# Feed-forward chunks in pairs: up, up, down, down instead of up, down

## The chip, the cores and the metric

The kernel runs on all 8 cores of one Trainium2 chip. Each core computes 512 of the 4096 output rows and repeats the work that needs all rows. The time is that of the slowest core, in device microseconds (us). A core has TensorE (PE, matmuls; PEld is its weight load), VectorE (DVE), ScalarE (ACT), GpSimd (POOL) and SyncE (SP, which issues the DMAs).

## The reference, cut to what matters

Four residual blocks follow one another: a graph block, a feed-forward block for the better-scored half of the rows, a second graph block, and a mixture of experts. The change touches the second one.

```
u = x + gnn0(layernorm(x))                 # 4096 x 128, every core computes all rows
z = layernorm(u)
w = z @ wr + br                            # router score of each row
h = gelu(z @ w1 + b1)                      # 128 -> 512
y = (h @ w2 + b2) * w                      # 512 -> 128
x = u + where(row is among the best N/2 - 1 by w, z + y, z)
```

The later blocks need `layernorm(x)` of every row, so each core runs the feed-forward block over all 4096 rows.

## The kernel before

**Chunks.** The 4096 rows are `NC` = 8 chunks of `CW` = 512. For the graph block (`main1`), TensorE runs f32r matmuls over chunk after chunk; from there until the second graph block (`neighbours`) comes the feed-forward stage, some 60 us, in which this change lies. All order is written out by hand: one instruction stream for each engine, with counting semaphores between them.

**One chunk f of the stage.** `turn(f)` (PE, 4 transposes, L1280) puts the normed chunk into bank 5. ACT's `ffn_in(f)` copies it twice (L593 `zT`, L594 `zp`, the high part) and POOL's `zp_low(f)` (L474) subtracts to get the low part. `ffn_up(f, k)` (PE) makes hidden block k, k = 0 to 3, out of three f32r matmuls (L1225 to L1227) into bank `UP[k]`, with `UP = (2, 3, 6, 7)`. ACT's `ffn_hidden(f)` (L603) applies gelu to the four blocks. `ffn_down(f, k)` (PE, L1303, an f32 matmul that the profile shows as two records) adds block k into bank 0. ACT's `ffn_evac(f)` (L610) moves the sum to `yT`, `ffn_turn(f)` (PE, L1312) transposes it into bank 4, ACT's `ffn_scale(f)` (L618) multiplies by the row's score into `VM`, and POOL's `with_ffn(f)` (L483) adds the residual into `outt` (f even) or `x3` (f odd; "x" in the profile). `hidden(f)` and `parts(f)` have two buffers, by the parity of f.

**Order before.** PE runs up(f), `turn(f + 2)`, down(f - 1), and after the second block of up(f) `ffn_turn(f - 2)`. Each up or down block is followed by a *place*, counted 0 to 63.

**The search.** At the same time DVE finds the N/2 - 1 best rows by a radix search over the scores. Ten times it makes a partial count (L1053, L1054, L1017; the search step after it is L1057, L1058, L1059) and has PE sum it over the partitions (`count(n)`, L1348 to L1353). PE runs `count(n)` at place 16 + 4n, DVE stops until it is done. The first one follows the last chunk's norm and router score (L857 to L887) and the keys (L1005 to L1008). With the tenth count asked for, DVE runs a Newton reciprocal root over all chunks' variances (`newton`, L792 to L794, 128x48), ranks the ties (L1078 to L1090), and then selects chunk by chunk (`select`, L1103), with the moments of the last four chunks' `with_ffn` results and two more Newton runs between (`late_norm`). ACT turns each selected chunk into the normed `VM` (L697, L699) and PE's `neighbours(i)` (L1402) consumes it.

**POOL.** Its stream in the stage is nothing but the eight `zp_low` and eight `with_ffn`, each a 128x512 subtraction or addition whose operands all lie in SBUF.

```
            for f in range(NC):
                if f + 2 < NC:
                    zp_low(f + 2)
                if f >= 2:
                    with_ffn(f - 2)
```

Of the kernel before, what the change touches and what calls it, by code (L numbers as in the profile page):

```python
# [23 lines left out]
def build_program(nc, adj_tiles, x_in, x2_in, wpack_in, rows_in, moe_w1_in, moe_w2_in, sens_dram, parts_dram, out, cols, first_cols, rows):  # L24
# [14 lines left out]
    NC = N // CW  # L39
# [6 lines left out]
    HB = 4  # L46
# [32 lines left out]
    with ctx:  # L79
# [3 lines left out]
        def sem(name):  # L83
            return ctx.enter_context(nc.semaphore(name))
# [105 lines left out]
        def hidden(f):  # L190
            return hT2 if f % 2 else hT

        def parts(f):
            return zp2 if f % 2 else zp
# [19 lines left out]
        def xa(f):  # L214

            return x3 if f % 2 else outt

        bank = [ctx.enter_context(nc.psum_tensor(f"bank{i}", [P, 512], f32)) for i in range(8)]
        UP = (2, 3, 6, 7)
        COUNT, TURN, YTURN = 1, 5, 4  # L220

        def down_bank(f):
            return bank[5 if f == NC - 1 else 0]

        def own_half(e):

# [5 lines left out]
        def W(name):  # L232
            a, b = cols[name]
            return wp[:, a:b]
# [34 lines left out]
        up_done, h_ready, down_done = sem("up_done"), sem("h_ready"), sem("down_done")  # L269
        yT_ready, yt_done, y_ready, xa_ready, xa_used = sem("yT_ready"), sem("yt_done"), sem("y_ready"), sem("xa_ready"), sem("xa_used")  # L270
        upw_ready, zphi_ready, zplo_ready = sem("upw_ready"), sem("zphi_ready"), sem("zplo_ready")
# [127 lines left out]
        def _(pool):  # L399
# [70 lines left out]
            def zp_low(f):  # L470

                pool.wait_ge(zT_ready, f + 1)
                pool.wait_ge(zphi_ready, f + 1)
                pool.tensor_tensor(parts(f)[1][:, :], zT[:, :], parts(f)[0][:, :].bitcast(f32), ALU.subtract).then_inc(zplo_ready, 1)  # L474

            def with_ffn(f):

                pool.wait_ge(u_ready, NC)
                pool.wait_ge(y_ready, CT * (f + 1))
                if f >= 2:  # L480

                    pool.wait_ge(xa_used, CT * (f - 1))
                pool.tensor_tensor(xa(f)[:, :, :], XU[:, f * CT:(f + 1) * CT, :], VM[:, f * CT:(f + 1) * CT, :], ALU.add).then_inc(xa_ready, 1)  # L483
# [17 lines left out]
            zp_low(0)  # L501
            zp_low(1)
            pool.wait_ge(unit_done, ALL1)
            for f in range(NC):
                if f + 2 < NC:
                    zp_low(f + 2)
                if f >= 2:
                    with_ffn(f - 2)
            with_ffn(NC - 2)
            with_ffn(NC - 1)  # L510

# [31 lines left out]
        def _(act):  # L543
# [40 lines left out]
            def ffn_in(f):  # L584

                act.wait_ge(zT_done, f + 1)
                if f:

                    act.wait_ge(zplo_ready, f)
                if f >= 2:  # L590

                    act.wait_ge(up_done, HB * (f - 1))
                act.activation(zT[:, :], bank[TURN][:, :], ACT.Copy).then_inc(zT_ready, 1)  # L593
                act.activation(parts(f)[0][:, :], bank[TURN][:, :], ACT.Copy).then_inc(zphi_ready, 1)  # L594

            def ffn_hidden(f):
                for k in range(HB):
                    a = cols["ffn_b1"][0] + k
                    act.wait_ge(up_done, HB * f + k + 1)
                    if f >= 2:  # L600

                        act.wait_ge(down_done, HB * (f - 2) + k + 1)
                    act.activation(hidden(f)[:, k, :], bank[UP[k]][:, :], ACT.Gelu_apprx_tanh, bias=wp[:, a:a + 1]).then_inc(h_ready, 1)  # L603

            def ffn_evac(f):
                act.wait_ge(down_done, HB * (f + 1))
                if f:

                    act.wait_ge(yt_done, f)
                act.activation(yT, down_bank(f)[:, :], ACT.Identity, bias=W("ffn_b2")).then_inc(yT_ready, 1)  # L610

            def ffn_scale(f):

                act.wait_ge(yt_done, f + 1)
                act.wait_ge(w_ready, f + 1)
                for k in range(CT):
                    t = f * CT + k
                    act.activation(VM[:, t, :], bank[YTURN][:, k * D:(k + 1) * D], ACT.Copy, scale=wtok[:, t:t + 1]).then_inc(y_ready, 1)  # L618
# [59 lines left out]

            act.wait_ge(unit_done, ALL1)
            ffn_in(1)  # L680
            for f in range(NC):
                ffn_hidden(f)
                if f + 2 < NC:
                    ffn_in(f + 2)
                if f:
                    ffn_evac(f - 1)
                    ffn_scale(f - 1)


            for i in range(NC):  # L690
# [531 lines left out]
        def _(pe):  # L1222
            def split3(dst, whi, wlo, mhi, mlo, start, stop):

                pe.matmul(dst, whi, mhi, start=start, stop=False)  # L1225
                pe.matmul(dst, whi, mlo, start=False, stop=False)  # L1226
                return pe.matmul(dst, wlo, mhi, start=False, stop=stop)  # L1227
# [25 lines left out]
            def last_layer(i, b):  # L1253

                if i:
                    pe.wait_ge(m_ready, 6 * NC - 6 + 3 * (1 - b) + i)
                else:
                    pe.wait_ge(ax_evac, 2 - b)
                    pe.wait_ge(w0_scaled, 2)
                pe.matmul(bank[(1, 3)[b]][:, :], gnnw[b][i], ms[:, b, :], start=True, stop=True).then_inc(lay_done, 1)  # L1260
# [13 lines left out]
            def turn(f):  # L1274
                pe.wait_ge(z1_ready, CT * (f + 1))
                if f:

                    pe.wait_ge(zphi_ready, f)
                for t in range(CT):
                    last = pe.transpose(bank[TURN][:, t * P:(t + 1) * P], VM[:, f * CT + t, :], ident[:, :])  # L1280
                last.then_inc(zT_done, 1)

            def ffn_up(f, k):
                pe.wait_ge(zplo_ready, f + 1)
                if f:

                    pe.wait_ge(h_ready, HB * (f - 1) + k + 1)
                else:

                    pe.wait_ge(m_ready, 6 * NC - 3)  # L1290
                w = slice(k * P, (k + 1) * P)
                split3(bank[UP[k]][:, :], upw[0][:, w], upw[1][:, w], parts(f)[0][:, :], parts(f)[1][:, :], True, True).then_inc(up_done, 1)

            def ffn_down(f, k):
                pe.wait_ge(h_ready, HB * f + k + 1)
                if k == 0 and 0 < f < NC - 1:

                    pe.wait_ge(yT_ready, f)
                if k == 0 and f == NC - 1:

                    pe.wait_ge(zphi_ready, f + 1)
                a = cols["ffn_w2"][0] + k * D
                pe.matmul(down_bank(f)[:, :], wp1[:, a:a + D], hidden(f)[:, k, :], start=k == 0, stop=k == HB - 1).then_inc(down_done, 1)  # L1303

            def ffn_turn(f):
                pe.wait_ge(yT_ready, f + 1)

                pe.wait_ge(merge_read, NC)
                if f:
                    pe.wait_ge(y_ready, CT * f)  # L1310
                for t in range(CT):
                    last = pe.transpose(bank[YTURN][:, t * P:(t + 1) * P], yT[:, t * P:(t + 1) * P], ident[:, :])  # L1312
                last.then_inc(yt_done, 1)
# [46 lines left out]
            place = 0  # L1360

            def between(place):
                if place in LAYERS_AT:
                    last_layer(LAYERS_AT[place], 0)
                if place == MERGE_AT:
                    merge(NC, (0,)).then_inc(merge_done, 1)
                if place in COUNT_AT:
                    count(COUNT_AT[place])
                return place + 1
# [1 line left out]
            turn(1)  # L1371
            merge(NC, (1,))
            last_layer(0, 0)
            for f in range(NC):
                for k in range(HB):
                    ffn_up(f, k)
                    place = between(place)
                    if k == 1 and f >= 2:
                        ffn_turn(f - 2)
                if f + 2 < NC:  # L1380
                    turn(f + 2)
                if f:
                    for k in range(HB):
                        ffn_down(f - 1, k)
                        place = between(place)
            for k in range(HB):
                ffn_down(NC - 1, k)
                place = between(place)
                if k == 1:
                    ffn_turn(NC - 2)  # L1390
            for n in range(10):
                if COUNT_FROM + COUNT_STEP * n >= place:
                    count(n)
# [228 lines left out]
```

## Time and profile before

| | |
|---|---|
| time, median of 3 runs | 576.3 us (575.44 to 577.03) |
| the profiled execution's own time | 577.37 us |
| its span on the slowest core (core 0) | 575.7 us (other cores 571.7 to 573.1) |
| PE busy in the span | 546.9 us (95%) |
| DVE, ACT, POOL busy | 419.8, 349.2, 178.1 us |
| last graph chunk of the first block ends, feed-forward stage starts | about 422 us |
| last down block ends, `neighbours` starts | about 485 us |
| second graph block's last chunk can start | 505.2 us |

The 1.7 us between span and time lie around the first and the last instruction. In the stage the chain of work that ends last jumps between PE and DVE, because each of the ten counts ties them together. How long a step lasts is read from the timeline; who waits is read from the idle time in brackets behind a row, with its releaser.

### The profile page before, as it was taken

How to read it: one execution, taken by the hardware profiler on the slowest of the kernel's cores; microseconds unless marked ns; L12 is line 12 of the kernel's file. 1: busy time of each engine (PE TensorE's matmuls, PEld its weight loads, DVE VectorE, ACT ScalarE, POOL GpSimd, SP SyncE). 2: the span in 40 equal slices, each digit the busy share in tenths (PEclk: the TensorE clock that was granted, in tenths of full speed). 3: DMA queues.
4: the chain of work that ended last, by engine and by line, in shares of the span. 5: the costliest groups of instructions: out<-in, count | busy, mean ns of one | idle time of the engine just before them, and what ended most of it. 6: DMA issues, size and time to landing. Idle time of an engine off the chain costs nothing.

```text
span 575.7 us, 7130 instructions; the slowest of 8 cores (571.7 to 575.7 us)
## 1 busy us (share of the span) xinstructions
PE 546.9 (95%) x2461; PEld 438.0 (76%) x2461; DVE 419.8 (73%) x793; ACT 349.2 (61%) x513; POOL 178.1 (31%) x171
## 2 busy tenths in 40 slices
PE   2688989999999999999999999999999999999997
PEld 2476868888888888888888888888865666887785
DVE  3374966687768869777886966667659788938896
ACT  4567657568657657865765763455336766637663
POOL 4677940022031002203120220341203331306784
PEclk9979989999999999999999999999999999999999
DMA  8966867759986887997899697897049701930000
GB/s 213 353 187 219 245 230 223 237 184 308 286 275 248 269 288 194 302 293 234 272 294 277 214 307 227 214 272 242 4 149 313 268 1 36 281 124 1 2 1 18
DMA packets 36868, 119.53 MB, mean 208 GB/s; under 512 B 3936, under 2 KB 4704, under 8 KB 36704
## 3 DMA queue, kind: packets, MB, share of 16 engines
q1 hardware_dynamic: 36832, 119.08, 66.7%
q8 instruction: 19, 0.31, 0.2%
q14 instruction: 17, 0.14, 0.1%
HBM read 102.03 MB, written 17.04 MB: 207 GB/s over the span
## 4 chain that ended last, share of the span: by engine, by line
PE 74%; DVE 12%; POOL 6%; ACT 3%; DMA 2%; issue 2%; SPq 1%; DVEq 0%; ACTq 0%; POOLq 0%
PE bank L1225 22%; PE bank L1227 21%; PE bank L1226 21%; PE bank L1270 3%; PE bank L1303 2%; DMA raw<-adj_tiles_dram 2%; PE bank L1402 2%; DVE XU L1103 1%; ACT hT L557 1%; POOL gparts L458 1%; ACT ahi L567 1%; DVE rs_y L794 1%; POOL gparts L462 1%; PE bank L1260 1%; DVE hfull L1148 1%
## 5 line engine op out<-in xcount | busy, mean ns | idle before, releaser
L827 DVE TENSOR_TENSOR alo<-raw,ahi 128x1024 fp32r<-128x1024 f32 x128 | 167.6, 1316 | 106.6 <-ACT ahi L567 105.7
L1225 PE MATMUL bank<-ahi,xhi 128*128 128x512 f32 x512 | 204.9, 400 | 18.6 <-DVE alo L827 17.8
L567 ACT ACTIVATE ahi<-raw 128x1024 fp32r<-128x1024 f32 x128 | 134.9, 1058 | 129.4 <-PE bank L1227 117.2
L1226 PE MATMUL bank<-alo,xhi 128*128 128x512 f32 x512 | 201.8, 394 | 0.0
L1227 PE MATMUL bank<-ahi,xlo 128*128 128x512 f32 x512 | 201.2, 393 | 0.0
L1225 PEld LDWEIGHTS bank<-ahi,xhi 128*128 128x128 f32 x512 | 97.5, 190 | 41.8 <-DVE alo L827 19.5
L1226 PEld LDWEIGHTS bank<-alo,xhi 128*128 128x128 f32 x512 | 97.7, 191 | 20.8 <-issue 0.7
L1227 PEld LDWEIGHTS bank<-ahi,xlo 128*128 128x128 f32 x512 | 97.5, 190 | 21.0
L491 POOL TENSOR_TENSOR phi<-stage,cp 128x512 fp32r<-128x512 f32 x16 | 20.7, 1291 | 116.3 <-DMA stage<-moe_w_dram 116.3
L467 POOL TENSOR_SCALAR rs_v<-mv 128x4 f32<-128x4 f32 x7 | 2.5, 358 | 155.1 <-DVE mv L866 155.1
L539 POOL TENSOR_TENSOR hlo<-hfull,hhi 128x512 fp32r<-128x512 f32 (+1 forms) x24 | 31.6, 1345 | 12.3 <-ACT hhi L739 12.2
L1402 PE MATMUL bank<-wt,VM 128*128 128x256 f32 x128 | 28.6, 380 | 1.3 <-ACT VM L699 1.3
L1303 PE MATMUL bank<-hT,wp 128*128 128x512 f32 x64 | 29.5, 599 | 0.0
L493 POOL TENSOR_TENSOR plo<-stage,phi 128x512 fp32r<-128x512 f32 x16 | 27.9, 1743 | 1.3
L636 ACT ACTIVATE ms<-bank,wp 128x512 f32<-128x512 f32 x42 | 27.6, 674 | 1.1 <-PE bank L1227 1.1
L1402 PEld LDWEIGHTS bank<-wt,VM 128*128 128x128 f32 x128 | 23.9, 190 | 5.3 <-issue 2.3
L844 DVE SCALAR_TENSOR_TENSOR sens<-sens 128x1024 f32<-128x1024 f32 x16 | 25.1, 1570 | 0.0
L850 DVE SCALAR_TENSOR_TENSOR sens<-sens 128x1024 f32<-128x1024 f32 x16 | 25.1, 1567 | 0.0
L474 POOL TENSOR_TENSOR zp<-zT,zp 128x512 fp32r<-128x512 f32 x8 | 11.0, 1379 | 43.2 <-ACT zp L594 43.2
L914 DVE TENSOR_TENSOR mparts<-ms,mparts 128x512 fp32r<-128x512 f32 x28 | 22.1, 829 | 0.0
L603 ACT ACTIVATE hT<-bank,wp 128x512 f32<-128x512 f32 x32 | 19.9, 711 | 3.5 <-PE bank L1227 3.4
L557 ACT ACTIVATE hT<-XU,nmr,rs_y 128x128 f32<-128x128 f32 x32 | 13.1, 482 | 10.6 <-POOL nmr L426 10.6
(231 smaller groups left out, 805.2 us busy)
## 6 DMA issues: line engine op xcount, KB each, us to landing
raw<-adj_tiles_dram SPq DMA_DIRECT2D x128, 512.0 KB, 5.9
sens<-adj_tiles_dram SPq DMA_DIRECT2D x16, 512.0 KB, 7.4
sens_dram<-sens SPq DMA_DIRECT2D x16, 512.0 KB, 7.0
wt<-sens_dram SPq DMA_DIRECT2D x8, 1024.0 KB, 12.0
stage<-moe_w_dram SPq DMA_DIRECT2D x16, 256.0 KB, 6.3
parts_dram<-phi SPq DMA_DIRECT2D x16, 256.0 KB, 6.2
parts_dram<-plo SPq DMA_DIRECT2D x16, 256.0 KB, 6.8
w1hi<-parts_dram SPq DMA_DIRECT2D x4, 512.0 KB, 21.5
```

The lines of the kernel that those rows point to most:

```text
L493: pool.tensor_tensor(lo, src, hi.bitcast(f32), ALU.subtract).then_inc(wlo_ready, 1)
L539: pool.tensor_tensor(hlo[e % 2][:, k, h], hfull[e % 2][:, k, h], hhi[e % 2][:, k, h].bitcast(f32), ALU.subtract).then_inc(hlo_ready, 1)
L567: act.activation(ahi[n % R1][:, :], raw[n % A1][:, :], ACT.Copy).then_inc(hi_ready, 1)
L636: act.activation(ms[:, b, :], bank[2 + b][:, :], ACT.Relu, bias=wp[:, a:a + 1]).then_inc(m_ready, 1)
L827: dve.tensor_tensor(alo[n % R1][:, :], raw[n % A1][:, :], ahi[n % R1][:, :].bitcast(f32), ALU.subtract).then_inc(lo_ready, 1)
L844: dve.scalar_tensor_tensor(out=sens[s][:, :], in0=sens[s][:, :], scalar=1.0, in1=sens[s][:, :], op0=ALU.is_lt, op1=ALU.mult).then_inc(msk_ ...
L850: dve.scalar_tensor_tensor(out=sens[s][:, :], in0=sens[s][:, :], scalar=2.0, in1=sens[s][:, :], op0=ALU.subtract, op1=ALU.mult).then_inc(q ...
L1225: pe.matmul(dst, whi, mhi, start=start, stop=False)
L1226: pe.matmul(dst, whi, mlo, start=False, stop=False)
L1227: return pe.matmul(dst, wlo, mhi, start=False, stop=stop)
L1303: pe.matmul(down_bank(f)[:, :], wp1[:, a:a + D], hidden(f)[:, k, :], start=k == 0, stop=k == HB - 1).then_inc(down_done, 1)
L1402: last = pe.matmul(bank[(2, 0)[h]][:, HALF[h]], VM[:, i * CT + t, :], wt[i][:, t, HALF[h]], start=i == 0 and t == 0, stop=i == NC - 1 and ...
```

## The change

PE, ACT and POOL handle chunks f and f + 1 together. PE runs eight up blocks (four of f, four of f + 1), then four down blocks of f and four of f + 1. `turn(f + 2)` and `turn(f + 3)` stand before the first and the second group of down blocks. The even chunk's down sum stays in bank 0, the odd one's goes to bank 7 (`UP[3]`), which makes two waits necessary: the first down block of an odd chunk waits until all its four gelus have read their banks, and the last up block of the next even chunk waits until bank 7 has been evacuated. `ffn_turn(f)` of an even chunk stands after the second down block of f + 1, that of an odd chunk after the second up block of the next even one. ACT and POOL are reordered to match. The places of the counts keep their numbers, and thus some counts now follow another kind of block.

```diff
         def down_bank(f):
-            return bank[5 if f == NC - 1 else 0]
+            return bank[UP[HB - 1] if f % 2 else 0]
...
-            for f in range(NC):
-                if f + 2 < NC:
-                    zp_low(f + 2)
-                if f >= 2:
-                    with_ffn(f - 2)
+            for f in range(2, NC, 2):
+                zp_low(f)
+                zp_low(f + 1)
+                with_ffn(f - 2)
+                with_ffn(f - 1)
             with_ffn(NC - 2)
             with_ffn(NC - 1)
...
-            for f in range(NC):
+            for f in range(0, NC, 2):
                 ffn_hidden(f)
+                if f:
+                    ffn_scale(f - 1)
+                ffn_hidden(f + 1)
                 if f + 2 < NC:
                     ffn_in(f + 2)
-                if f:
-                    ffn_evac(f - 1)
-                    ffn_scale(f - 1)
+                ffn_evac(f)
+                if f + 3 < NC:
+                    ffn_in(f + 3)
+                ffn_scale(f)
+                if f + 2 < NC:
+                    ffn_evac(f + 1)
...
+                if k == HB - 1 and f % 2 == 0 and f:
+
+                    pe.wait_ge(yT_ready, f)
...
-                if k == 0 and 0 < f < NC - 1:
-
-                    pe.wait_ge(yT_ready, f)
-                if k == 0 and f == NC - 1:
-
-                    pe.wait_ge(zphi_ready, f + 1)
+                if k == 0 and f % 2 == 0 and f:
+
+                    pe.wait_ge(yT_ready, f - 1)
+                if k == 0 and f % 2:
+
+                    pe.wait_ge(h_ready, HB * (f + 1))
...
-            for f in range(NC):
+            for f in range(0, NC, 2):
                 for k in range(HB):
                     ffn_up(f, k)
                     place = between(place)
-                    if k == 1 and f >= 2:
-                        ffn_turn(f - 2)
+                    if k == 1 and f:
+                        ffn_turn(f - 1)
+                for k in range(HB):
+                    ffn_up(f + 1, k)
+                    place = between(place)
                 if f + 2 < NC:
                     turn(f + 2)
-                if f:
-                    for k in range(HB):
-                        ffn_down(f - 1, k)
-                        place = between(place)
-            for k in range(HB):
-                ffn_down(NC - 1, k)
-                place = between(place)
-                if k == 1:
-                    ffn_turn(NC - 2)
+                for k in range(HB):
+                    ffn_down(f, k)
+                    place = between(place)
+                if f + 3 < NC:
+                    turn(f + 3)
+                for k in range(HB):
+                    ffn_down(f + 1, k)
+                    place = between(place)
+                    if k == 1:
+                        ffn_turn(f)
```

POOL before, from the last graph chunk to the end of the stage. `zp` rows are `zp_low` (chunks 0 to 4 in the first row), `outt` and `x` rows are `with_ffn` of an even and of an odd chunk.

```order
L474 TENSOR_TENSOR zp<-zT,zp 128x512 x5
L483 TENSOR_TENSOR outt<-XU,VM 128x512
L474 TENSOR_TENSOR zp<-zT,zp 128x512
L483 TENSOR_TENSOR x<-XU,VM 128x512
L474 TENSOR_TENSOR zp<-zT,zp 128x512
L483 TENSOR_TENSOR outt<-XU,VM 128x512
L474 TENSOR_TENSOR zp<-zT,zp 128x512
L483 TENSOR_TENSOR x<-XU,VM 128x512
```

The same place of POOL's stream now:

```order
L474 TENSOR_TENSOR zp<-zT,zp 128x512 x4
L483 TENSOR_TENSOR outt<-XU,VM 128x512
L483 TENSOR_TENSOR x<-XU,VM 128x512
L474 TENSOR_TENSOR zp<-zT,zp 128x512 x2
L483 TENSOR_TENSOR outt<-XU,VM 128x512
L483 TENSOR_TENSOR x<-XU,VM 128x512
L474 TENSOR_TENSOR zp<-zT,zp 128x512 x2
```

The low parts of chunks 4 and 6 now stand behind the residual additions of chunks 1 and 3, and each of the sixteen steps is released by another moment of ACT's stream.

PE before, from the count at place 40 (the seventh) to that at place 44 (the eighth): `hT,wp` rows are down blocks, `zp,upw` rows three to an up block, `ident,VM` a `turn`.

```order
L1350 MATMUL bank<-cnt,ones 128x15
L1303 MATMUL bank<-hT,wp 128x512 x3
L1225 MATMUL bank<-zp,upw 128x512
L1226 MATMUL bank<-zp,upw 128x512
L1227 MATMUL bank<-zp,upw 128x512
L1350 MATMUL bank<-cnt,ones 128x15
```

PE now, between the same two counts:

```order
L1359 MATMUL bank<-cnt,ones 128x15
L1312 MATMUL bank<-hT,wp 128x512 x3
L1286 MATMUL bank<-ident,VM 128x128 x4
L1312 MATMUL bank<-hT,wp 128x512
L1359 MATMUL bank<-cnt,ones 128x15
```

The eighth count stood behind an up block of chunk 6 and now stands behind a down block of chunk 5.

## Rows read from the trace of the kernel before

**Rows 1.** Busy time by engine in one stretch, with granted clock and DMA.
```profile
core 0: us, PE busy (x) PEld busy (x) DVE busy (x) ACT busy (x) POOL busy (x), PEclk, DMA share, GB/s
442.50:485.00 42.50, 42.49 (x161) 24.70 (x160) 35.60 (x132) 27.46 (x62) 13.37 (x10) 1.00 0.35 114
```

**Rows 2.** The chain that ended last, in order of time: start, length, what.
```profile
448.56 0.44 PE bank L1280 x4
449.00 0.86 PE bank L1303 x2
...
480.67 3.75 DVE XU L1103 x14
...
504.64 0.39 ACT VM L699
505.17 3.69 PE bank L1402 x16
```

**Rows 3.** Timeline of PE: start, length, what, idle before it and releaser.
```profile
429.45 1.13 PE L1270 MATMUL bank<-wp,ms 128*128 128x128 f32 x8 [0.24 <-DVE ms L959]
...
431.55 0.40 PE L1225 MATMUL bank<-zp,upw 128*128 128x512 f32 x1
...
432.24 0.39 PE L1225 MATMUL bank<-zp,upw 128*128 128x512 f32 x1
...
442.35 0.18 PE L1350 MATMUL bank<-cnt,ones 128*128 128x15 bf16 x1 [0.20 <-DVE cnt L1017]
...
467.76 0.18 PE L1350 MATMUL bank<-cnt,ones 128*128 128x15 bf16 x1
...
505.17 3.69 PE L1402 MATMUL bank<-wt,VM 128*128 128x256 f32 x16 [1.26 <-ACT VM L699]
```

**Rows 4.** Timeline of POOL in the stage.
```profile
432.31 1.31 POOL L474 TENSOR_TENSOR zp<-zT,zp 128x512 fp32r<-128x512 f32 x1 [7.14 <-ACT zp L594]
435.61 1.28 POOL L474 TENSOR_TENSOR zp<-zT,zp 128x512 fp32r<-128x512 f32 x1 [1.99 <-ACT zp L594]
...
467.71 1.29 POOL L483 TENSOR_TENSOR x<-XU,VM 128x512 f32<-128x512 f32 x1
...
477.60 1.27 POOL L483 TENSOR_TENSOR x<-XU,VM 128x512 f32<-128x512 f32 x1 [5.83 <-ACT VM L618]
...
490.51 1.31 POOL L483 TENSOR_TENSOR x<-XU,VM 128x512 f32<-128x512 f32 x1 [3.87 <-ACT VM L618]
```

**Rows 5.** Timeline of DVE in the stage.
```profile
432.73 0.91 DVE L785 TENSOR_SCALAR rs_v<-mv 128x4 f32<-128x4 f32 x1
...
434.08 0.16 DVE L792 SCALAR_TENSOR_TENSOR rs_t<-rs_y 128x4 f32<-128x4 f32 x1
...
435.66 1.25 DVE L794 SCALAR_TENSOR_TENSOR rs_y<-rs_t,rs_y 128x4 f32<-128x4 f32 x1
...
439.73 0.18 DVE L1005 TENSOR_SCALAR keyt<-wtok 128x32 int32<-128x32 int32 x1
...
468.46 0.55 DVE L1059 SCALAR_TENSOR_TENSOR Tlo<-digit,Tlo 128x1 f32<-128x1 f32 x1
...
470.01 0.66 DVE L1017 TENSOR_REDUCE cnt<-ms 128x15 bf16<-128x480 f32 x1
...
474.68 0.20 DVE L792 SCALAR_TENSOR_TENSOR rs_t<-rs_y 128x48 f32<-128x48 f32 x1
...
477.39 0.16 DVE L1078 TENSOR_SCALAR kleft<-bank 128x1 f32<-128x1 f32 x1
...
478.10 0.24 DVE L1084 SCALAR_TENSOR_TENSOR rank<-rw,equals,bank 128x32 f32<-128x32 f32 x1
478.37 0.52 DVE L1086 TENSOR_TENSOR kleft<-kleft,late_equals 128x1 f32<-128x1 f32 x1
...
490.71 1.12 DVE L794 SCALAR_TENSOR_TENSOR rs_y<-rs_t,rs_y 128x12 f32<-128x12 f32 x1
```

**Rows 6.** Timeline of ACT: copies in, evacuation, scaling.
```profile
434.87 0.60 ACT L594 ACTIVATE zp<-bank 128x512 fp32r<-128x512 f32 x1
437.68 0.69 ACT L610 ACTIVATE z<-bank,wp 128x512 f32<-128x512 f32 x1 [2.21 <-PE bank L1303]
439.49 1.15 ACT L618 ACTIVATE VM<-bank,wtok 128x128 f32<-128x128 f32 x4 [1.13 <-PE bank L1312]
```

## The prediction

> **What bounds the kernel now.** First the busy table of the stage: from 442.5 to 485 us PE is busy 42.49 of 42.50 us at a granted clock of 1.00 [rows 1]. There is no idle time on PE that a better order of up and down blocks could fill. Then the timeline of PE for unit prices: two up blocks in a row start 0.69 apart (431.55 and 432.24) [rows 3], a down block is 0.86 and a turn 0.44 [rows 2]. No price depends on what stood before, so switching between up and down costs nothing that pairing could save.
>
> Next, who ends last behind the stage. `neighbours` of the last chunk starts at 505.17 after PE has waited 1.26 us for ACT's last normed tile [rows 3], and the chain reaches that tile through DVE's selects (480.67) and ACT's 504.64 [rows 2]. So the end is set by DVE's search, and PE has 1.26 us to spare at that point. The search is tied to PE by the counts: the first one found PE waiting 0.20 us for DVE (442.35) [rows 3]. The last that holds DVE back is the eighth (467.76) [rows 3]. After it DVE runs to its tenth request and into the Newton run at 474.68 [rows 5] on its own; the ninth and tenth answers come before it needs them.
>
> Last, the odd lengths on DVE. A 128x4 step lasts 0.16, but one at 432.73 lasts 0.91 and one at 435.66 lasts 1.25 [rows 5]. Both end with a POOL step: 432.31 + 1.31 = 433.62 against 432.73 + 0.91 = 433.64, and 435.61 + 1.28 = 436.89 against 436.91 [rows 4, 5]. The same holds at 468.46 (0.55, POOL until 469.00), 478.37 (0.52, until 478.87) and 490.71 (1.12, until 491.82) [rows 4, 5]. A step that reads PSUM, at 478.10 in the middle of POOL's step, takes its 0.24 unhindered [rows 4, 5]. So a DVE step with all operands in SBUF that meets a POOL step is **held** to its end, and what a moved POOL step costs depends on what DVE does at that moment.
>
> **The change part by part.** No work is added: PE, ACT and POOL do the same blocks. The sum is the shift of DVE's chain from before to after, made on the profiled execution (577.37 us, 1.1 over the median of 576.3).
>
> *PE's order.* From the end of the merge (429.45 + 1.13 = 430.58 [rows 3]) to the first count PE now runs up(1), turn, down(0), turn, down(1) with one `ffn_turn`, and one block of up(2): 5 up blocks 3.45, 8 down blocks 6.88, three turns 1.32 = 11.65, arrival 442.2. Before it ran 8 up, 5 down, 4 turns = 11.58. At the eighth count the order has traded one up block for a down block: +0.86 - 0.69 = **+0.17**, on the path.
>
> *The new waits of PE.* The evacuation (0.69 [rows 6]) of an odd chunk starts when its down ends, and `ffn_turn` of it comes two up blocks later (1.38): 0.7 us of margin. Bank 7 is needed four blocks later, with more. The four gelus of the odd chunk are done over 2 us before its down. Nothing is queued behind these waits that would run late: **0**. If the cover were gone, each of the three pair boundaries would stall PE, and so all counts behind it.
>
> *POOL step 1, `zp_low(2)`.* ACT now does all gelus of chunk 1 first. up(1) ends at 430.58 + 2.76 = 433.3, gelu +0.7, `ffn_in(2)` about 1.1, POOL at 435.2. The step at 432.73 is free and gains 0.75, but POOL now falls into the four tiles of the norm that used to follow 436.91, and holds them. DVE stands at about 437.5 at the end of the norm instead of 438.1.
>
> *POOL step 2, `zp_low(3)`.* down(0) ends at 437.2, evacuation, `ffn_in(3)`: POOL from 439.05 to 440.34. DVE reaches the keys (L1005, 439.73 before [rows 5]) at 439.1 and is held to 440.36. From the end of that step to the first count is 442.35 - 439.91 = 2.44 [rows 3, 5]: PE can count at 442.80 against 442.35, **+0.45**. PE, there at 442.2, waits 0.6. Bounds: 0 (if the four key steps slip by before POOL starts) to +0.7.
>
> *POOL steps 3 and 4, `with_ffn(0)`, `with_ffn(1)`.* The first is released when DVE has finished the state of chunk 8, just after the first count, and holds L1059: the second count is asked for at about 446.4, PE is there at 446.3. With the 0.18 of a count that was waited for, **+0.28** (0 to 0.4). The second one (447.5 to 448.8) lies over L1054, and the third count comes **+0.1** late (0 to 0.2). From there to the eighth count DVE has over 0.4 us to spare each time.
>
> *`zp_low(7)`.* POOL starts after down(4), an evacuation (0.69), two copies and a gap: 1.9 us after the end of down(4). The eighth count comes 1.3 after it (a turn, a down block). So POOL starts 0.55 to 0.6 after the count, and L1059 stands 0.52 behind it (467.94, 468.46 [rows 3, 5]). The hold takes the rest of the search step: from count to L1017 about 2.55 instead of 2.07 (467.94 to 470.01 [rows 3, 5]), **+0.5** (+0.2 to +0.75). A small hold (0.13) on the moments after it goes: **-0.13**.
>
> *`with_ffn(5)`.* ACT can scale chunk 5 only between the gelus of chunks 6 and 7: after the last block of up(6), a gelu and the scaling (1.15 [rows 6]), so POOL starts 1.2 us after PE reaches the tenth count, at 477.3. Newton runs from 474.68 + 1.45 = 476.1 to 478.8 (2.71 before, to 477.39 [rows 5]). It is held for about 1.1 us, where before the same POOL step (477.60) caught only L1086 for 0.35 [rows 4, 5]: **+0.7**. Bounds: -0.35, if 128x48 steps are not held (no row shows one wholly inside a POOL step), to +0.95.
>
> *`with_ffn(7)`.* It follows PE's shift (+1.0), DVE's chain shifts by over 2, so POOL catches the second Newton run earlier: **+0.2** (0 to 0.3). `with_ffn(6)` waits for DVE's moments as before and moves with it.
>
> Sum: 0.17 + 0.45 + 0.28 + 0.1 + 0.5 - 0.13 + 0.7 + 0.2 = **+2.3 us**. PE reaches the last `neighbours` about 1 us later itself and still waits, for longer. 577.37 + 2.3 = 579.7 for such an execution, and 576.3 + 2.3 = **578.6** for the median.
>
> A rule beside this. The Trainium skill (SBUF — State Buffer, section Who interferes with whom) says that GpSimd and a VectorE instruction with two SBUF inputs or in a two-port mode lock each other out of a shared port pair for a whole instruction. By it the 128x48 Newton steps are held as the narrow ones are, and the sum stays 2.3; without it the term of `with_ffn(5)` would be -0.35 and the sum 1.25.
>
> **Rivals.** *The holds miss (not slower).* The mechanism is one place: POOL's `with_ffn(5)` against Newton, with `zp_low(3)` and `zp_low(7)` beside. It decides if ACT releases them more than 1.2 us earlier, before Newton begins, or if key and search steps slip by. Then only PE's order and crumbs are left, +0.2 to +0.6: 576.3 + 0.2 = 576.5. For it: before, the steps that collided cost little, since counts had slack. Against it: each release follows from ACT rows, and POOL has to start somewhere in DVE's nearly gapless run after the eighth count.
>
> *The holds miss everywhere (faster).* The old ones go too: 0.39 at 468.46, 0.35 at 478.37, 0.95 at 490.71 [rows 5], and the first count no longer waits (0.15): 0.17 - 1.84 = -1.7, 574.6. A rule points the same way. The Trainium skill (Perfetto Trace Analysis, section Matmul Optimizations) wants matmuls back-to-back in batches since the engine's power follows its use, and pairing makes longer batches. The granted clock is 1.00 over the stage [rows 1], so the trace leaves it nothing to give.
>
> *PE stalls at the pair boundaries (slower still).* If ACT is late with the evacuation of the odd chunk by more than the 0.7 us margin, because the scaling of the even one (1.15 [rows 6]) delays it, PE stalls three times, say 0.5 each on top: 578.6 + 1.5 = 580.1. Against it: the scaling starts 1.7 us before the down ends.
>
> *The order isn't what it says:* excluded by the two instruction lists.
>
> **How the numbers follow.** About 0.3% or 1.7 us is what a measurement here can tell from no change, so slower by that means above 578.0. Forecast 0.70, of which three quarters lie above 578.0 (its own range by the term bounds 577.0 to 579.8); holds miss 0.18; faster 0.05; PE stalls 0.07. Slower: 0.70 x 0.77 + 0.07 = 0.61. Same: 0.16 + 0.18 = 0.34. Faster 0.05. The range from 576.3 (most of the first rival) to 579.8 leaves out the faster case and most of the PE stalls.
>
> **What would show it.** In the profile of the changed kernel: PE still without gaps but for 0.6 us before the first count and some 0.2 before the second; POOL's `zp` step over a key step L1005 of about 1.2 us; a search step L1059 or L1053 over 1 us behind the eighth count; one 128x48 Newton step of over 1 us and no long L1086; PE's wait before the last `neighbours` at 2 us or more instead of 1.26. I am wrong if Newton is untouched, if PE idles at up or `ffn_turn` of a new pair, or if the last `neighbours` starts, counted from the merge, less than 1 us later than before.

## The result and the profile after

| | before | changed |
|---|---|---|
| median | 576.27 us (22 runs) | 578.39 us (22 runs) |
| ratio | | 1.0039, 95% interval 1.0026 to 1.0052 |
| the profiled execution's own time | 577.37 us | 581.27 us |
| its span, slowest core | 575.7 us | 579.6 us |
| start of the last merge group, median of cores | 427.0 us | 427.1 us |
| from there to the last chunk's `neighbours`, median of cores | 75.53 us | 77.42 us |
| from the start of that `neighbours` to the end of the span, median of cores | 70.53 us | 70.56 us |

The changed kernel is 2.1 us slower by the medians and 0.39% by the ratio, which leaves out the runs in which the cores of a die showed a lower granted clock; the interval begins at 0.26% and so excludes no change. Every core runs the same stage from the last merge group on, so the cleanest measure is the **stretch** from the start of that group to the start of the last chunk's `neighbours`. It is 75.40 to 75.72 us on the eight cores before and 77.33 to 77.73 after: +1.9 us. The profiled executions differ by more (3.9) because core 6, the slowest of the changed one, reached the merge at 431.54 and core 0, the slowest before, at 429.45 (the other cores between 425.2 and 429.8); these 2.1 us lie ahead of the change.

The busy table of the changed kernel over the same 42.5 us (from 2.3 later; the merge is 2.1 later) answers to [rows 1]:

```profile
core 6: us, PE busy (x) PEld busy (x) DVE busy (x) ACT busy (x) POOL busy (x), PEclk, DMA share, GB/s
444.80:487.30 42.50, 42.27 (x168) 25.67 (x167) 35.15 (x124) 28.65 (x63) 13.68 (x10) 1.00 0.35 109
```

PE is idle 0.23 us in it, where it was 0.01 before: 0.07 at the second count and 0.15 around the tenth. The granted clock is 1.00. The timeline of PE shows its three marks, which answer to [rows 3]:

```profile
431.54 1.13 PE L1276 MATMUL bank<-wp,ms 128*128 128x128 f32 x8 [0.24 <-DVE ms L965]
...
444.69 0.18 PE L1359 MATMUL bank<-cnt,ones 128*128 128x15 bf16 x1 [0.36 <-DVE cnt L1023]
...
509.04 3.26 PE L1415 MATMUL bank<-wt,VM 128*128 128x256 f32 x14 [2.30 <-ACT VM L705]
```

The first count waits longer for DVE, and PE's idle time before the last `neighbours` is 2.30 instead of 1.26 (median of cores 2.11 instead of 1.06). POOL's stream, with the steps that answer to [rows 4] and those between them that met DVE:

```profile
437.31 1.38 POOL L474 TENSOR_TENSOR zp<-zT,zp 128x512 fp32r<-128x512 f32 x1 [10.06 <-ACT zp L594]
441.16 1.27 POOL L474 TENSOR_TENSOR zp<-zT,zp 128x512 fp32r<-128x512 f32 x1 [2.47 <-ACT zp L594]
445.31 1.29 POOL L483 TENSOR_TENSOR outt<-XU,VM 128x512 f32<-128x512 f32 x1 [2.88 <-DVE XU L887]
449.45 1.29 POOL L483 TENSOR_TENSOR x<-XU,VM 128x512 f32<-128x512 f32 x1 [2.86 <-ACT VM L618]
...
471.34 1.29 POOL L474 TENSOR_TENSOR zp<-zT,zp 128x512 fp32r<-128x512 f32 x1 [1.74 <-ACT zp L594]
...
479.17 1.29 POOL L483 TENSOR_TENSOR x<-XU,VM 128x512 f32<-128x512 f32 x1 [4.37 <-ACT VM L618]
```

And DVE's timeline, where each of them has its long step (answering to [rows 5]):

```profile
437.21 2.08 DVE L876 TENSOR_SCALAR VM<-x,mv,rs_y 128x128 f32<-128x128 f32 x4
...
440.97 0.18 DVE L1011 TENSOR_SCALAR keyt<-wtok 128x32 int32<-128x32 int32 x1
441.18 1.29 DVE L1012 TENSOR_TENSOR key<-wtok,keyt 128x32 int32<-128x32 int32 x1
...
445.53 0.17 DVE L1064 TENSOR_REDUCE digit<-thr 128x1 f32<-128x15 f32 x1
445.73 0.88 DVE L1065 SCALAR_TENSOR_TENSOR Thi<-digit,Thi 128x1 f32<-128x1 f32 x1
...
449.54 1.72 DVE L1060 TENSOR_TENSOR ms<-khi,thr 128x480 f32<-128x480 f32 x1
...
471.53 1.13 DVE L1059 TENSOR_SCALAR thr<-steps,Tlo 128x15 f32<-128x15 f32 x1
...
477.98 0.20 DVE L798 SCALAR_TENSOR_TENSOR rs_t<-rs_y 128x48 f32<-128x48 f32 x1
...
479.19 1.34 DVE L800 SCALAR_TENSOR_TENSOR rs_y<-rs_t,rs_y 128x48 f32<-128x48 f32 x1
...
482.82 0.16 DVE L1092 TENSOR_TENSOR kleft<-kleft,late_equals 128x1 f32<-128x1 f32 x1
...
484.23 4.29 DVE L1109 SCALAR_TENSOR_TENSOR XU<-VM,sel,XU 128x128 f32<-128x128 f32 x16
```

Read the two fences side by side: `zp_low(2)` from 437.31 holds the norm's tiles (four of them last 2.08, and 1.12 at 436.94 in the kernel before), `zp_low(3)` from 441.16 holds the key step at 441.18, `with_ffn(0)` from 445.31 holds L1065, `with_ffn(1)` from 449.45 holds L1060, `zp_low(7)` from 471.34 holds L1059, `with_ffn(5)` from 479.17 holds a 128x48 Newton step. L1092, the counterpart of the 0.52 at 478.37 in [rows 5], is free at 0.16. The reduction L1064 lies inside `with_ffn(0)` and keeps its 0.17.

Laid against the start of the merge group (429.45 before, 431.54 after), the path grows so. The marks compare core 0 before with core 6 after, the two slowest; the last column but one has the same section from the medians of all eight cores.

| mark | before | after | growth so far | of this section | the same, medians | forecast |
|---|---|---|---|---|---|---|
| first count starts | 12.90 | 13.15 | +0.25 | +0.25 | +0.24 | +0.45 |
| second count ends | 16.47 | 16.96 | +0.49 | +0.24 | +0.23 | +0.28 |
| eighth count ends | 38.49 | 39.26 | +0.77 | +0.28 | +0.28 | +0.27 |
| Newton starts | 45.23 | 46.44 | +1.21 | +0.44 | +0.47 | +0.37 |
| select starts | 50.68 | 52.69 | +2.01 | +0.80 | +0.75 | +0.70 |
| select of chunk 4 starts | 63.50 | 65.65 | +2.15 | +0.14 | -0.14 | +0.20 |
| last `neighbours` starts | 75.72 | 77.50 | +1.78 | -0.37 | +0.06 | 0 |

The last two sections differ between the columns because they differ from core to core within each kernel. The last one is 11.83 to 11.85 us long on seven of the eight cores before and on six after, and 12.22 on core 0 before and cores 0 and 2 after. One step of the last Newton run makes the difference. Core 0 before:

```profile
498.61 1.01 DVE L787 TENSOR_SCALAR rs_y<-rs_t 128x4 int32<-128x4 int32 x1
```

and core 6 after:

```profile
502.86 0.54 DVE L793 TENSOR_SCALAR rs_y<-rs_t 128x4 int32<-128x4 int32 x1
```

### The profile page after: what moved, and what is told of

It reads as the page before. It is cut to its first block, busy times and chain, and to the rows that moved or that the text cites. A ratio compares the mean times of both kernels' runs of the same rounds, so it can differ in the third digit from the quotient of the medians.

```text
span 579.6 us, 7130 instructions; the slowest of 8 cores (574.0 to 579.6 us)
## 1 busy us (share of the span) xinstructions
PE 547.3 (94%) x2461; PEld 437.9 (76%) x2461; DVE 420.9 (73%) x793; ACT 350.6 (60%) x513; POOL 183.6 (32%) x171
## 4 chain that ended last, share of the span: by engine, by line
PE 71%; DVE 12%; POOL 7%; ACT 4%; issue 2%; DMA 2%; SPq 0%; POOLq 0%; DVEq 0%; ACTq 0%
PE bank L1231 21%; PE bank L1233 21%; PE bank L1232 21%; PE bank L1276 3%; PE bank L1312 2%; ACT hT L557 2%; PE bank L1415 2%; DMA raw<-adj_tiles_dram 2%; DVE XU L1109 1%; POOL xlo L437 1%; ACT ahi L567 1%; POOL rs_y L424 1%; POOL gparts L458 1%; POOL gparts L462 1%; PE bank L1266 1%
## 5 line engine op out<-in xcount | busy, mean ns | idle before, releaser
L491 POOL TENSOR_TENSOR phi<-stage,cp 128x512 fp32r<-128x512 f32 x16 | 22.9, 1430 | 112.5 <-DMA stage<-moe_w_dram 112.5
L493 POOL TENSOR_TENSOR plo<-stage,phi 128x512 fp32r<-128x512 f32 x16 | 29.9, 1867 | 1.3
L603 ACT ACTIVATE hT<-bank,wp 128x512 f32<-128x512 f32 x32 | 21.1, 703 | 7.2 <-PE bank L1233 6.9
```

The source lines that it names most:

```text
L493: pool.tensor_tensor(lo, src, hi.bitcast(f32), ALU.subtract).then_inc(wlo_ready, 1)
```

## Experiments

All compare the stretch, read on all eight cores of one profiled execution (median; in a kernel the cores differ by some 0.1 us, with single ones up to 0.4 longer), and the time against the kernel before on the same chip, whose median was 576.2 to 576.4 each time. "Short" kernels leave out part of a POOL step's columns, as their expectation says.

**1 and 2. Are POOL's steps the cause, or PE's order?** Both kernels with POOL's steps of the stage cut to a few columns:

```diff
-                pool.tensor_tensor(parts(f)[1][:, :], zT[:, :], parts(f)[0][:, :].bitcast(f32), ALU.subtract).then_inc(zplo_ready, 1)
+                w = CW if f < 2 else 8
+                pool.tensor_tensor(parts(f)[1][:, 0:w], zT[:, 0:w], parts(f)[0][:, 0:w].bitcast(f32), ALU.subtract).then_inc(zplo_ready, 1)
...
-                pool.tensor_tensor(xa(f)[:, :, :], XU[:, f * CT:(f + 1) * CT, :], VM[:, f * CT:(f + 1) * CT, :], ALU.add).then_inc(xa_ready, 1)
+                pool.tensor_tensor(xa(f)[:, :, 0:2], XU[:, f * CT:(f + 1) * CT, 0:2], VM[:, f * CT:(f + 1) * CT, 0:2], ALU.add).then_inc(xa_ready, 1)
```

> The kernel before, in which POOL's fourteen steps of the feed-forward stage (low parts of chunks 2 to 7 and all eight residual additions) cover only 8 columns, or 2 per tile, instead of 512; a memset of outt stands ahead of the stage. The numbers of these rows are then wrong, the instruction order and all waits stay. Measure: from the start of the last merge group on PE to the start of the last chunk's neighbours, 75.5 us before (median of cores), 77.4 changed. Theory (DVE steps are held by POOL steps): the holds of 0.39, 0.13, 0.35 and 0.95 after the eighth count and the 0.15 before the first go; PE had 1.26 to spare, so the stretch ends up bound by PE, 74.1 to 74.3; time -1.3 us. Rival (PE's order and new waits set the time, POOL is off the path): 75.5, time unchanged.

> The same shortening in the changed kernel. Theory: without holds only PE's order is left, and since PE ends last there, the stretch is as long as in the shortened kernel before to within 0.2 us (74.1 to 74.5); against the full changed kernel 3.1 us less. Rival (PE's order, the new bank and its waits cost the 1.9 us): it stays 1.9 us longer than the shortened kernel before, 77.4 or 76.0 if PE is bound.

Measured: stretch 73.73 before, 73.68 changed; times 573.84 (ratio 0.9964, 0.9946 to 0.9982) and 574.13 (0.9956, 0.9931 to 0.9981). PE's timeline of the short changed kernel, core 1:

```profile
424.63 1.13 PE L1278 MATMUL bank<-wp,ms 128*128 128x128 f32 x8 [0.24 <-DVE ms L967]
...
437.25 0.18 PE L1361 MATMUL bank<-cnt,ones 128*128 128x15 bf16 x1
...
497.42 1.05 PE L1425 MATMUL bank<-XU,ident 128*128 128x128 f32 x8
498.31 3.62 PE L1417 MATMUL bank<-wt,VM 128*128 128x256 f32 x16
```

The last `neighbours` follows the residual matmuls without idle time, so the stretch now ends with PE in both. With the same PE order, the same bank 7 and the same new waits, the changed kernel is as fast as the one before once POOL is short. The rival "PE's order, bank or waits cost the time" has fallen. Both are about 0.5 shorter than I expected; in both the first count came sooner than the one step taken off allowed for (12.53 and 12.61 after the merge, against 12.91 before). What PE's order alone adds to DVE's chain, which the stretches could hide here, shows at Newton's start, 44.38 against 44.55: 0.17, the term of the prediction.

**3. `with_ffn(5)` alone**, in the changed kernel:

```diff
+                w = 2 if f == 5 else D
-                pool.tensor_tensor(xa(f)[:, :, :], XU[:, f * CT:(f + 1) * CT, :], VM[:, f * CT:(f + 1) * CT, :], ALU.add).then_inc(xa_ready, 1)
+                pool.tensor_tensor(xa(f)[:, :, 0:w], XU[:, f * CT:(f + 1) * CT, 0:w], VM[:, f * CT:(f + 1) * CT, 0:w], ALU.add).then_inc(xa_ready, 1)
```

> The changed kernel in which only with_ffn(5) covers 2 columns per tile (rows of chunk 5 are wrong). Theory: no 128x48 Newton step is held (one lasted 1.34), select starts about 1.1 us earlier, with_ffn(7) may catch the second Newton run at another place; stretch 76.2 to 76.5 instead of 77.4, time -1.0 us. Rival (POOL is off the path): nothing changes, 77.4.

Measured: stretch 76.32; time 577.19 (1.0009, 0.9994 to 1.0024). Select starts 51.62 after the merge instead of 52.69. The hold of one Newton step is worth 1.1 us to the end of the stretch.

**4. The same step, full, at another moment.**

```diff
                 pool.wait_ge(y_ready, CT * (f + 1))
+                if f == 5:
+                    pool.wait_ge(dve_s, 214)
```

> The changed kernel, nothing left out, with_ffn(5) waits until DVE has finished the big Newton run and its shift (a wait on DVE's own step counter), so that it falls on the steps that read PSUM, as it happened to in the kernel before. Theory: Newton is free, L1086's counterpart is held for about 0.35, so 0.75 us less: 76.6 to 76.8, time -0.75 us. Rival (only the amount of POOL work counts, or POOL is off the path): 77.4. A second rival (the delay of the residual addition itself costs): over 77.4.

Measured: stretch 76.77, select at 51.92; time 576.83 (1.0024, 1.0006 to 1.0041; that interval overlaps the changed kernel's 1.0026 to 1.0052, so the gain is shown by the stretch and not by the time). POOL's step and what DVE does under it (core 4):

```profile
475.07 1.26 POOL L485 TENSOR_TENSOR x<-XU,VM 128x512 f32<-128x512 f32 x1 [6.11 <-DVE kleft L1086]
```

```profile
475.49 0.18 DVE L1091 TENSOR_TENSOR tots<-tots,bank 128x32 f32<-128x32 f32 x1
475.59 0.24 DVE L1092 SCALAR_TENSOR_TENSOR rank<-rw,equals,bank 128x32 f32<-128x32 f32 x1
475.86 0.49 DVE L1094 TENSOR_TENSOR kleft<-kleft,late_equals 128x1 f32<-128x1 f32 x1
```

The steps with an operand in PSUM (`bank`) run through, the first without one is held for 0.3, to the end of POOL's. All of POOL's work is there, made later by a wait, and the stretch is 0.65 us shorter. So it is not the amount of POOL work that counts here, but what DVE does under it.

**5. The reverse, in the kernel before.** Only POOL's moment changes:

```diff
                 pool.wait_ge(y_ready, CT * (f + 1))
+                if f == 5:
+                    pool.wait_ge(nmr_ready, 1)
```

> The kernel before with one wait more and nothing else: POOL's with_ffn(5) waits for DVE's nmr_ready, so it no longer falls on the steps that read PSUM but on the selects (two SBUF inputs each) that follow. PE's and ACT's order, banks and waits are those before. Theory: L1086 is free (-0.35), a select is held for about 1.1, so the last neighbours comes 0.75 to 1.1 us later than 75.5, at 76.3 to 76.6, and time +0.8: about half of the change's loss by one wait on POOL. Rival (only a new PE or ACT order can cost): 75.5, no change or 0.35 less.

Measured: stretch 76.18 (+0.65, a little under the expected 0.75 to 1.1); time 577.19 (1.0018, 0.9997 to 1.0038, so by the time alone not clear of no change). The sixteen selects (core 2) last 5.29 instead of about 4.28:

```profile
479.14 5.29 DVE L1105 SCALAR_TENSOR_TENSOR XU<-VM,sel,XU 128x128 f32<-128x128 f32 x16
```

A third of the change's loss in the stretch appears without any change on PE or ACT.

**6. `zp_low(3)` alone**, in the changed kernel:

```diff
+                w = 8 if f == 3 else CW
-                pool.tensor_tensor(parts(f)[1][:, :], zT[:, :], parts(f)[0][:, :].bitcast(f32), ALU.subtract).then_inc(zplo_ready, 1)
+                pool.tensor_tensor(parts(f)[1][:, 0:w], zT[:, 0:w], parts(f)[0][:, 0:w].bitcast(f32), ALU.subtract).then_inc(zplo_ready, 1)
```

> The changed kernel in which only zp_low(3) covers 8 columns (rows of chunk 3 are wrong). In the changed kernel it runs over the key steps (POOL 9.62 to 10.89 us after the start of the last merge group) and the first count starts 13.16 after that start, against 12.91 before; PE is there at 12.61, by the kernel with all POOL steps short. Theory: without it PE no longer waits, the first count starts at 12.6, and since all later POOL steps are released by PE and ACT, which move with it, the same holds come 0.5 us earlier: stretch 76.8 to 77.0 instead of 77.4, time -0.5 us. Rival (counts behind absorb it, as they have slack): first count at 12.6 but the ninth and the stretch unchanged, 77.4.

Measured: first count at 12.62, as expected. The ninth starts at 41.89 instead of 42.92, and the stretch is 76.34: 1.08 less, twice the 0.54 of the first count and twice what was expected. From the first count to the third it took 6.82 instead of 7.31: DVE, no longer behind, was already inside the 128x480 step when `with_ffn(1)` came, and this time POOL had to wait (its step lasted 1.68). So the waits at the second and third count were largely a consequence of the first. But the time was 578.61 (1.0047, 1.0026 to 1.0068), no better than the changed kernel. Neither theory had that, and it led to the next part.

**7 and 8. What lies behind the stretch.** On seven of the eight cores of that run the part behind the stretch lasted 72.1 to 72.3 instead of 70.5, and on two of eight (0 and 3) in the changed kernel's own profile. PE on core 0 and core 5 of the changed kernel:

```profile
503.77 5.38 PE L1415 MATMUL bank<-wt,VM 128*128 128x256 f32 x16 [2.50 <-ACT VM L705]
```

```profile
503.44 3.69 PE L1415 MATMUL bank<-wt,VM 128*128 128x256 f32 x16 [2.11 <-ACT VM L705]
```

The same sixteen matmuls take 5.38 on one and 3.69 on the other. The stages of core 0 show the granted clock (the last column but two):

```profile
503.00:505.00 2.00, 1.23 (x6) 1.13 (x7) 0.00 (x0) 1.96 (x6) 0.00 (x0) 0.99 0.67 270
505.00:507.00 2.00, 2.00 (x6) 1.55 (x5) 0.00 (x0) 1.20 (x3) 0.00 (x0) 0.50 0.04 14
507.00:509.00 2.00, 2.00 (x8) 1.62 (x7) 0.00 (x0) 0.00 (x0) 0.00 (x0) 0.66 0.00 0
509.00:511.00 2.00, 2.00 (x13) 1.82 (x12) 1.23 (x7) 0.00 (x0) 0.00 (x0) 1.00 0.00 0
```

After PE's idle time the clock falls to 0.50, the level of 1.2 GHz, while PE is already busy again. To test it, three useless matmuls in the idle time:

```diff
             residual_in()
+            for t in range(3):
+                pe.matmul(bank[3][:, HALF[0]], VM[:, t, :], wt[0][:, t, HALF[0]], start=True, stop=True)
```

> The kernel with only zp_low(3) short, and three matmuls more on PE (128x256, f32, about 0.44 each, into the unused bank 3) between the residual matmuls and PE's wait for the last chunk. In the kernel without them the stretch from merge to last neighbours was 1.08 us shorter than in the changed kernel, yet its time was not shorter, and on 7 of 8 cores the part behind the stretch took 72.2 instead of 70.5. Theory (PE's idle time of over 2 us there lets the granted clock fall to 0.5, and the first matmuls after it run at that clock): PE idles 0.8 to 1.2, the part behind is 70.5 on all cores, stretch as before 76.3, time -1.5 us, to about 577.2. Rival (the longer part behind has another cause, such as the DMAs or the shortened step): 72.2 stays on most cores.

> The changed kernel, nothing left out, with the same three matmuls. It has 2 of 8 cores with 72.1 behind the stretch in its profile, the others 70.5. Theory: all eight at 70.5, stretch unchanged at 77.4, time -0.3 to -0.7 us against the changed kernel (578.4): what is left of the loss, 1.5 to 1.9 us, is the stretch. Rival (none of the loss comes from the clock): 578.4.

Measured: with `zp_low(3)` short, PE idles 0.80 to 1.19, all eight cores have 70.5 to 70.6 behind the stretch (76.31), and the time is 576.77 (1.0009, 0.9986 to 1.0032), 1.8 less than without the three matmuls (1.0009 against 1.0047, though the two intervals just overlap). In the changed kernel all eight cores have 70.5 to 70.7 too, but the time is 578.54 (1.0037, 1.0021 to 1.0052), the same as 578.39. So the clock costs 1.65 us on each core where it falls, and this accounts for experiment 6 having gained nothing in time; for the changed kernel's own median it was not visible, and my 0.3 to 0.7 was wrong.

**9. Useful work in that idle time.**

```diff
-    APART = 3
+    APART = 4
```

> The changed kernel with APART = 4: neighbours of chunk 3 runs both halves at once, so its second half (1.76 us of PE work) fills the wait before the last chunk instead of standing behind it. Theory: PE idles 0.3 to 0.7 there, no core's clock falls, stretch 77.4, and behind it the second sum is done 1.76 us earlier, which helps as far as the chain then runs through PE: 68.8 to 70.5 behind, time -0.3 to -2.0 us. Rival (behind the stretch DVE's chain sets the time): 70.5.

Measured: PE idles 0.35 to 0.73, stretch 77.36, behind it 69.47 instead of 70.56; time 576.91 (1.0019, 1.0004 to 1.0034), 1.5 below the changed kernel's median; the intervals overlap. By the part behind the stretch, PE's idle time was worth 1.1 us when useful work filled it, where three empty matmuls left that part at 70.5.

**10 and 11. The holds that both kernels have.** Before the last chunk can be selected, POOL's `place_ones` (for the experts) lay over the last Newton run. It can wait:

```diff
                 pool.wait_ge(xa_used, T)
+                pool.wait_ge(z2_ready, T)
...
-            for half, buf in enumerate((outt, x3)):
-                act.wait_ge(ones_placed, half + 1)
-                act.activation(pick[:, half * E // 2:(half + 1) * E // 2, :], buf[:, :, :], ACT.Copy).then_inc(pick_ready, 1)
...
             first_half(1)
+            for half, buf in enumerate((outt, x3)):
+                act.wait_ge(ones_placed, half + 1)
+                act.activation(pick[:, half * E // 2:(half + 1) * E // 2, :], buf[:, :, :], ACT.Copy).then_inc(pick_ready, 1)
             experts_in(1)
```

> The kernel before with place_ones (POOL's memsets and selects for the expert masks) waiting until ACT has normed all tiles, and ACT's two copies of them placed behind first_half(1). Before, these POOL steps lay over the last chunk's Newton run, whose steps lasted 0.53, 1.01, 0.54, 0.55 instead of 0.17. Theory: that run is 1.5 to 2.0 us shorter and the end is set by PE, which waited 1.06 to 1.26: the stretch 74.4 to 74.6 instead of 75.5, time -1.0 us. Rival (these holds are not on the path, or the moved work hurts the experts): no gain, or a loss behind the stretch.

> The same move of place_ones in the changed kernel. Theory: DVE's chain loses some 1.6 to 2.0 us, PE waited 2.1 to 2.5: 75.5 to 75.9 instead of 77.4, time -1.7 us against the changed kernel, about equal to the kernel before. Rival: no gain.

Measured: in the kernel before, stretch 74.34 and time 574.56 (0.9973, 0.9956 to 0.9990), the fastest version that leaves nothing out. In the changed one 75.78 and 575.87 (0.9993, 0.9973 to 1.0013). In the kernel with the move, one step of the last Newton run:

```profile
496.02 0.17 DVE L786 TENSOR_SCALAR rs_v<-mv 128x4 f32<-128x4 f32 x1
```

and the same step in the changed kernel without it:

```profile
502.08 0.54 DVE L791 TENSOR_SCALAR rs_v<-mv 128x4 f32<-128x4 f32 x1
```

## Why the prediction came out, point by point

**Time and direction.** 578.6 forecast, 578.39 measured, slower; +2.3 against +2.1. In the stretch, which is what the sum adds up, it is +1.9. The sum was 0.4 too large, and that the time came closer than this is chance: its interval reaches from +1.5 to +3.0. The forecast's own range was said to follow from the bounds of the terms; added up, these give 576.2 to 579.6 and not 577.0 to 579.8.

**PE has nothing to gain, the new waits cost nothing.** Shown by the two short kernels: equal stretches, and in the changed one no idle time on PE from merge to last `neighbours` but at counts.

**PE's order, +0.17.** Shown at Newton's start in the same two kernels.

**`zp_low(3)`, +0.45.** The mechanism is right and the term was mis-sized: the first count moved by 0.25. POOL started where I had it (9.62 after the merge group; 439.05 in the old count of time is 9.60), but DVE was there earlier than I had it, at 9.43 and not at 9.65. So the first key step had just ended (440.97 + 0.18 = 441.15, POOL at 441.16) and the second was held (1.29): a step of 0.2 had slipped by. That possibility stood in the bounds.

**`with_ffn(0)` and `with_ffn(1)`, +0.28 and +0.1.** Measured 0.24 for the section of the first, and 0.28, with PE's order in it, for the next six counts. But experiment 6 shows that these terms are not of their own: take the first hold away and most of them go. I added them as if independent.

**`zp_low(7)`, +0.5 - 0.13.** 0.44 measured for the section. Of the two steps that I had named, the second was held (L1059 in the changed kernel, L1053 before), as POOL came 0.54 after the count.

**`with_ffn(5)`, +0.7.** 0.80 measured; taking it away gave 1.1, parking it 0.65, moving it badly in the old kernel cost 0.65. Whether 128x48 steps are held had no row before; one lasted 1.34 here. The rule cited from the Trainium skill (SBUF — State Buffer, section Who interferes with whom) agrees with these traces: steps with two SBUF inputs that began inside a POOL step were held (L1065, L1060, L800), and those with an operand in `bank` were not. L1059 and L876 have one SBUF input and were held too, which fits the rule if they run in a two-port mode; no run here shows whether they do. The prediction's own wording, all operands in SBUF, is too wide: the reduction L1064 was not held. A step that began at the same moment as POOL's was not held either (L1065 at 471.34, 0.16, with POOL at 471.34).

**`with_ffn(7)`, +0.2.** This term missed, in sign too on most cores. The pair of slowest cores shows +0.14, the medians -0.14. Before, POOL held a step of the second Newton run for 1.27 to 1.29 on six cores and for 1.12 to 1.14 on two, one of them core 0, from which the term was worked out; after, it was 1.12 to 1.15 on six and 1.23 and 1.27 on two.

**The end of the stretch, 0.** Right for a core like its counterpart: the last section is 11.84 before and after on most cores. The -0.37 of the two slowest cores is the step of 1.01 against 0.54 shown above, which both kernels have in either length, and no effect of the change. Experiment 10 shows that this section had 1.2 us to give in the kernel before.

**"PE still waits, for longer", at no price.** Incomplete. The longer wait (2.1 to 2.5 instead of 0.9 to 1.3) was followed by a fall of the granted clock on two of the eight profiled cores, 1.65 us on each. In the changed kernel's median, filling the wait with warm matmuls made no difference that could be seen; with `zp_low(3)` short it did, 1.8 us.

**Rivals.** "The holds miss" fell (five of them stand in the timeline); "PE stalls at the pair boundaries" fell. The mechanism of the faster rival is real, if not for this change: without the holds by this stage's POOL steps the kernels run at 573.8 and 574.1.

## What to carry to other kernels

When a reordering leaves the bounding engine without gaps before and after, ask what it does to the others' moments: here sixteen POOL steps of unchanged work cost some 1.7 of the stretch's 1.9 us because they started at other times of DVE's serial chain. In a timeline, look for tiny steps with odd lengths and match their ends with POOL's; in these traces a POOL step cost nothing under DVE steps that read PSUM, under reductions (L1064, 0.17 as ever) and `bn_stats` (0.86 for four, at 470.58 before, under POOL's step at 470.49), and under the other steps of the path it cost up to nearly its length (1.34 instead of 0.21); where a DVE step had begun first, POOL waited instead (1.60 and 1.76 instead of 1.29). One wait can park a POOL step. Sum such terms only along the path, since the first hold can make the next. And read sections on all cores before explaining a tenth: two cores of one kernel differed here by 0.4 in the same section.

## What the runs showed of the hardware that I had not expected

- **PE's clock after a short idle time.** In all profiled cores of all runs whose idle time before the last `neighbours` was at most 1.85 us, the part behind took the usual time; where it was 2.05 to 2.51, on some cores the clock stayed at 1.00 and on others it fell to 0.50 soon after PE had resumed (2 of 8 cores in the changed kernel, 7 of 8 in experiment 6, and in experiment 5 the one core with 2.05), at 1.65 us each: 16 matmuls in 5.38 instead of 3.69. The length of the wait alone did not decide it: of two cores with 2.50 and 2.46 in the changed kernel, one fell. What else decides is open. The Trainium skill (TensorE: Matmul & The Clock Gate, section What's actually happening) says that throttled is the default state and activity releases it. The runs agree: with three useless matmuls in the gap, the part behind took 70.5 to 70.7 on all sixteen cores of the two kernels tried.
- **A hold in a big step.** L1060 (128x480) lasted 1.72 instead of 0.66 under a POOL step of 1.29 that began 0.09 before it, and ended 0.52 after it, where small held steps ended 0.01 to 0.07 after. By these lengths the held step seems to begin its own work shortly before POOL's ends; that is an estimate from the two numbers and not shown otherwise.
